# Weighing tiles after a step's last signs, and an epilogue split around the list, in a one-core graph attention kernel

## The edit

In TensorE's step the tiles of the step before are weighed behind all four chunks and behind `turn_slots`, instead of behind the second chunk. In the last step they are weighed behind the last `merge` and ahead of the last `turn_slots`. VectorE does `finish` and `invert` behind the list, at the end of its step, instead of ahead of the shortlist, and the last step's weights are made ahead of its list. ScalarE does `normalise` behind the fourth chunk in every step. With SUMS_LAG at 2.45, `tile_steps` moves tiles 11, 18, 19 and 24 to 27 one step later, and tiles 59 to 63 from steps 63, 64, 65, 66, 67 to steps 64, 65, 66, 67, 68.

```diff
--- before.py
+++ after.py
@@ -60,7 +60,7 @@
 GATHER_STEPS = 0.85
 INDEX_LAG = 2.3
 ROWS_LAG = -0.6
-SUMS_LAG = 2.05
+SUMS_LAG = 2.45
 PORTIONS = ((0, 4), (4, 6), (6, 8))
 STORES = tuple((t, t + OCTET) for t in range(0, 56, OCTET)) + ((56, 60), (60, 62), (62, 63), (63, 64))
 JB = 8
@@ -582,7 +582,7 @@
                         rectify_beside(k * CHUNKS + c)
                     if c == 0:
                         exponents_of(k - 1)
-                    if c == (2 if k < STEPS - 1 else 3):
+                    if c == CHUNKS - 1:
                         normalise_of(k - 2)
             for k in range(STEPS, last_step + 1):
                 exponents_of(k - 1)
@@ -721,15 +721,17 @@
                         spread_s1(0)
                     if c == 0 and k - 1 in number and units[number[k - 1]].split > 1:
                         merge(number[k - 1])
-                    if c == 1:
-                        for t in tiles(k - 1):
-                            weigh(t)
                 if k - 1 in number:
                     turn_slots(number[k - 1])
+                if k < STEPS - 1:
+                    for t in tiles(k - 1):
+                        weigh(t)
                 for t in tiles(k + 1):
                     if t % OCTET == 0 and t > 0:
                         spread_s1(t // OCTET)
             merge(len(units) - 1)
+            for t in tiles(STEPS - 2):
+                weigh(t)
             turn_slots(len(units) - 1)
             for k in range(STEPS - 1, last_step + 1):
                 for t in tiles(k):
@@ -1045,9 +1047,6 @@
                     place_unit(number[k - 1], listing)
                     if number[k - 1] == 0:
                         begin_tiles()
-                if not ends:
-                    finish_of(k - 2)
-                    invert_of(k - 1)
                 for t in tiles(k + 2):
                     if t % OCTET == 0 and t > 0:
                         part_s1(t // OCTET)
@@ -1056,16 +1055,17 @@
                         take_s1(t // OCTET)
                 if (k - u.first) % 2 == 1 or u.n == 1:
                     shortlist(k, u, listing)
-                if not ends:
-                    weights_of(k)
+                weights_of(k)
                 if k in number:
                     list_unit(number[k], listing)
                     if k == HEAD - 1:
                         begin_scores(setup)
+                if not ends:
+                    finish_of(k - 2)
+                    invert_of(k - 1)
             place_unit(number[STEPS - 1], listing)
             finish_of(STEPS - 3)
             invert_of(STEPS - 2)
-            weights_of(STEPS - 1)
             for k in range(STEPS, last_step):
                 logits_of(k)
                 finish_of(k - 2)
```

## What the kernel has to compute

```python
h = jnp.maximum(_layernorm(x, axis=-1), 0.0)          # x: (8192, 256) f32
h = h @ W1 + b1
e = leaky_relu((h @ a1)[:, None] + (h @ a2)[None, :] + b2, 0.2)
attention = softmax(where(adj > 0, e, -1e12), axis=1)  # adj: (8192, 8192) int32, very sparse
x = x + elu(attention @ h)
```

## The kernel as it stood

| | before |
|---|---|
| time, median of 3 runs | 905.42 us (905.01 to 906.88) |
| the profiled execution: its own time, span | 906.28 us, 904.4 us |
| PE busy | 623.8 us, 69% |
| DVE busy | 548.4 us, 61% |
| ACT busy | 598.4 us, 66% |
| POOL busy | 558.6 us, 62% |
| DMA, mean over the span | 373 GB/s |
| DMA busy share, 100 to 800 us | 1.01 to 1.02 in every stretch asked for |
| DMA busy share, 850 to 904.4 us | 0.28 |
| granted TensorE clock | 0.816 of full speed |
| chain of waits: largest lines | adj_sb<-adj 24%, PE L695 20%, DVE L838 7% |

### One profiled run, no edit

One profiled execution on the slowest core, in us unless ns is written; L12 is line 12 of the kernel. 1 busy time (PEld: TensorE's weight loads), 2 busy tenths in 40 slices (PEclk: granted clock), 3 DMA queues, 4 the chain that ended last, 5 costly groups with the idle time before them and its releaser, 6 DMA issues.

```text
span 904.4 us, 10522 instructions
## 1 busy us (share of the span) xinstructions
PE 623.8 (69%) x2690; PEld 392.5 (43%) x2728; DVE 548.4 (61%) x2490; ACT 598.4 (66%) x500; POOL 558.6 (62%) x570
## 2 busy tenths in 40 slices
PE   1888885474867667766786867767676676857475
PEld 1565662142544444543553434434443344524254
DVE  8888677453374746465465655474736665586833
ACT  2666567776767686777677777777777767777121
POOL 3222211677777777777757675747576677775642
PEclk9999998676878887877879786877868788787686
DMA  7999999999999999999999999999999999999821
GB/s 301 374 394 395 407 379 403 406 399 396 385 382 402 398 399 401 392 399 401 387 377 401 401 400 404 400 399 400 401 400 399 383 393 399 387 395 374 293 58 50
DMA packets 76734, 337.15 MB, mean 373 GB/s; under 512 B 15590, under 2 KB 29994, under 8 KB 43904
## 3 DMA queue, kind: packets, MB, share of 16 engines
q1 hardware_dynamic: 47664, 279.07, 78.5%
q0 software_dynamic: 29008, 57.39, 17.7%
HBM read 344.85 MB, written 16.81 MB: 400 GB/s over the span
## 4 chain that ended last, share of the span: by engine, by line
PE 30%; DMA 29%; DVE 25%; issue 7%; ACT 5%; POOL 4%; SPq 0%; POOLq 0%; DVEq 0%; ACTq 0%
DMA adj_sb<-adj 24%; PE ps L695 20%; DVE winners L838 7%; PE ps L654 5%; DMA x_sb<-x 4%; ACT signs L529 4%; POOL gathered L512 4%; DVE remaining L848 3%; PE ps L624 3%; DVE shortlists L845 2%; DVE exp_out L941 1%; DVE stats L749 1%; DVE x_sb L944 1%; DMA gathered<-table,index 1%; DVE slots L845 1%
## 5 line engine op out<-in xcount | busy, mean ns | idle before, releaser
L512 POOL DMA_INDIRECT gathered<-table,index x512 | 517.6, 1011 | 214.9 <-issue 153.6
L529 ACT ACTIVATE signs<-adj_sb,below 128x2048 bf16<-128x2048 int32 x256 | 508.7, 1999 | 137.4 <-DMA adj_sb<-adj 111.3
L695 PE MATMUL ps<-gathered,weights 128*128 128x258 f32 x1024 | 332.5, 496 | 87.7 <-DVE weights L925 77.3
L695 PEld LDWEIGHTS ps<-gathered,weights 128*128 128x128 f32 x1024 | 257.1, 257 | 174.7 <-issue 98.0
L838 DVE MAX8 winners<-ps 128x8 f32<-128x128 f32 x512 | 107.1, 281 | 202.2 <-PE ps L654 202.0
L654 PE MATMUL ps<-signs,scaled 128*64 128x512 bf16 (+2 forms) x1016 | 176.6, 416 | 74.0 <-ACT signs L529 73.4
L654 PEld LDWEIGHTS ps<-signs,scaled 128*64 128x64 bf16 (+2 forms) x1024 | 53.8, 109 | 157.9 <-ACT signs L529 102.2
L498 POOL DMA_DIRECT2D table<-gathered x32 | 22.8, 714 | 96.3 <-DVE s_cols L781 96.3
L624 PE MATMUL ps<-w_ext,gathered 128*128 128x258 f32 x256 | 63.3, 390 | 11.1 <-DVE s_cols L781 10.5
L555 ACT ACTIVATE exps<-logits,zero_col 128x64 f32<-128x64 f32 (+1 forms) x66 | 22.0, 338 | 63.5 <-DVE logits L909 63.4
L563 ACT ACTIVATE relu_out<-ps,recip 128x256 f32<-128x256 f32 x64 | 29.6, 463 | 45.5 <-DVE recip L936 45.3
(11 more groups left out here) (99 smaller groups left out, 441.1 us busy)
## 6 DMA issues: line engine op xcount, KB each, us to landing
adj_sb<-adj SPq DMA_DIRECT2D x256, 1024.0 KB, 13.1
table<-gathered POOLq DMA_DIRECT2D x32, 257.0 KB, 11.1
gathered<-table,index POOLq DMA_INDIRECT x512, 2.7
out<-x_sb SPq DMA_DIRECT2D x7, 1024.0 KB, 11.6
x_sb<-x POOLq DMA_DIRECT2D x13, 512.0 KB, 13.8
x_sb<-x SPq DMA_DIRECT2D x3, 512.0 KB, 8.1
out<-x_sb SPq DMA_DIRECT2D x1, 512.0 KB, 3.4
w_ext<-L_gnn_W SPq DMA_DIRECT2D x1, 256.0 KB, 3.7
```

Of the source, the lines that this page charges most:

```text
L512: pool.indirect_dma_start(out=gathered[:, t % RING, q, 0:ROW], out_offset=None, in_=table, in_offset=bass.IndirectOffsetOnAxis(ap=index[:, ...
L529: nc.scalar.activation(signs[:, n % SIGN_RING, :, :], adj_sb[:, n % ADJ_RING, :, :], ACT.Sign, bias=below[:, :]).then_inc(signs_done, 1)
L695: last = nc.tensor.matmul(out_ps[q], weights[:, q, i, :], gathered[:, t % RING, i, :], start=(i == 0), stop=(i == PAIRS - 1))
```

## On the chip

New time over old: 0.9929, so faster.

The kernel after takes 899.03 us (median of 8 runs, 895.58 to 902.69) against 905.21 us before (8 runs, 903.12 to 907.34). The ratio is 0.9929, with a 95% interval of 0.9907 to 0.9951.

The account below looks back on a forecast made before the run. Transfers of adj set the pace to about 754 us, then TensorE is on the chain. A 2.9 us upstream gain, 2.4 us with the gather pause repeated, was reckoned as 2.8 us: 902.6 us, range 898.5 to 907.5 us.

Parts of the forecast that it names:

- the hold that it named: In step 62 the last sign is ready at 829.08 us, but a weighing holds TensorE until 831.93 us and winners wait.
- 2.7 us from the stream: Over the last seven steps, chunks come back from 3.31 to 3.19 us each, about 22 x 0.12 = 2.7 us.
- a cost only: Step 62's tile, weighed behind the last merge, delays tile 61's gather to about 853.9 us: something is given back.
- The middle stays bound by the transfers: Up to about 754 us adj transfers set the pace, 3.19 us per chunk; no gain expected there.
- The two last lists keep this gain without adding to it: At the end the two last lists chain on VectorE and pass on the upstream gain, taken as 2.9 us.
- The order of the gathers: Behind the last merge and weighing, three tiles are gathered in one run from about 853.9 us, 31.2 us, to about 885 us.
- The pause of 1.6 us in the gathers: In the final gathers, the 1.6 us pause seen before might repeat, leaving a gain of 2.4 us.
- The forecast's last number: The gain for the whole kernel was finally reckoned as 2.8 us, giving 902.6 us.
- From its landing to the end the order is the same: From tile 62's landing, some 3 to 4 us earlier than 880.6 us, the order to the end is unchanged.
- The strongest way to the other side: Late weighing delays merges by up to 5 us; lists push back last winners, ending near 908 us; chance of slower 0.22.

## Afterwards

### Why the prediction was right, and which of its steps failed

The kernel became faster by 0.71% (interval 0.49% to 0.93%), 899.03 us against 905.21 us. The forecast was 902.6 us, in the range of 898.5 to 907.5 us: a gain of 2.8 us, where 6.2 us were measured. The direction was right, and so was the hold that it named, a weighing on TensorE ahead of VectorE's winners. That the time fell into the range, 0.5 us above its lower end, was partly luck: the term of which the gain was made, 2.7 us from the stream of `adj`, is not there, and what stood in its place was not in the sum.

- **Main cause.** Before, a weighing of 5.6 us stood on TensorE between a step's second and third chunk, ahead of packing that the winners need. In step 62 the last sign was ready at 826.0 us and the winners started at 832.98 us, 6.9 us later; now it is 2.5 us. In step 63 it was 8.9 us and is 4.3 us. The last list ends 4.8 us earlier, and from the last sign to its end it is 17.2 us in place of 21.8 us. These 4.6 us are the greater part of the 6.8 us between the two profiled executions; 2.0 us lie behind the list. With the new order in the last seven steps only, and tiles 59 to 63 one step later in the schedule, the gain was all there (ratio 0.9912).
- **The new place is needed in this order, and it is not enough.** With the weighing put back between the chunks and all else new, the gain was gone (ratio 1.0007), but mostly in another way: TensorE waited 5.95 us for ScalarE, ScalarE up to 9.5 us for VectorE, and the last sign came 11.3 us later. Moved alone, the weighing gave nothing (ratio 0.9998), though the last winners started 2.3 us earlier. With the new order from step 57 on but the old schedule it was nothing as well (0.9996). With the weighing moved, the last step's new order, the later normalise and the later schedule, but finish and invert ahead of the shortlist as before, it was 0.9942. What is shown is thus the gain of a set, made in the last seven steps. How it divides among the parts is open, and so is whether the schedule and the last step's order alone would give some of it, for this was not tried.
- **The last step.** The prediction took the last step's new order for a cost only. From the last list's end to the end it was 46.8 us before and 47.5 us with the weighing moved alone, and 43.6 to 44.8 us in the four kernels with the last step and the schedule of the kernel after. Part of this goes with the schedule: with tiles 58 and 59 both in step 63, as before, two tiles are weighed in one run behind the last list.
- **"The middle stays bound by the transfers": right.** The last sign starts at 835.61 us against 835.85 us, and the kernel with steps 0 to 56 as before kept the whole gain.
- **The step that failed: 2.7 us from the stream in the last seven steps.** The prediction took the sign that starts at 827.08 us for step 62's last, 22 chunks behind the one at 754.16 us, which made 3.31 us a chunk. Three more signs follow it before the stream ends, so it is step 63's first, 23 chunks behind, and the pace is 3.17 us, that of the middle. There was no loss in the stream to win back. What was there instead is the winners' wait behind signs that were ready, 5.5, 3.7, 6.2, 5.4, 6.9 and 8.9 us in steps 58 to 63, now 1.2, 0.7, 2.4, 0.7, 2.5 and 4.3 us. The sum had no term for it, though it named the hold. Its size at the last list's end is 4.6 us, against the 2.9 us of the forecast. ScalarE's last three signs before the change:

```profile
831.37 3.88 ACT L529 ACTIVATE signs<-adj_sb,below 128x2048 bf16<-128x2048 int32 x2
...
835.85 2.00 ACT L529 ACTIVATE signs<-adj_sb,below 128x2048 bf16<-128x2048 int32 x1 [0.60 <-DMA adj_sb<-adj]
```

- **"The two last lists keep this gain without adding to it": they added nothing and kept most.** The winners of step 62 start 6.2 us earlier and the last list ends 4.8 us earlier. The 1.4 us between them went at step 62's list, for whose merge VectorE now waits 2.62 us instead of 0.29 us.
- **The order of the gathers: right.** The gather of tile 61 was forecast for 853.9 us, behind the last merge and the weighing, and started at 852.99 us. Tile 62's logits were forecast 3 to 4 us earlier and came 5.2 us earlier, the 4.8 us of the list among them. The pause of 1.6 us in the gathers that was reckoned with did not come back. The forecast's last number was not worked out: 3 to 4 us less a pause of 1.6 us are 1.4 to 2.4 us, and it reckoned with 2.8 us.
- **"From its landing to the end the order is the same": the order is, the length is not.** From tile 62's logits to the end it was 23.8 us and is 22.2 us. Its last two weighings took 12.8 us at granted clocks of 0.59 and 0.57 and now take 11.0 us at 0.68 and 0.70. The Trainium skill, "TensorE: Matmul & The Clock Gate", under "HAM oscillation — how this bites in real kernels", has the array's clock fall back to half rate across waits for transfers. The trace agrees: in the weighing behind the wait for tile 62's rows the clock is 0.59 before and 0.68 after, and in the weighing ahead of that wait it is 1.00 in both. Why it fell less after the change is open.
- **The strongest way to the other side** was that late weighings delay the merges and the lists push back the winners, to about 908 us. Its first half came about in small in the kernel after, the 2.3 us more of waiting for step 62's merge, and did not take the gain. Two of the trial kernels met its like in full. With the weighing between the chunks and finish and invert behind the list, TensorE waited 5.95 us for ScalarE's normalise. With tile 59 in step 63, its weights waited 5.40 us ahead of the last list, and the whole gain was gone. The Trainium skill, "PSUM — Partial Sum Buffer", under "Engine vs sequencer instructions", says that ScalarE's and VectorE's queues are strictly first in, first out and that matmuls run in program order. The trace agrees: the list behind those weights needed nothing of them, had its shortlists merged at 847.3 us, and started at 852.9 us.

### What to carry to other kernels

Where engines run fixed programs, ask of every piece of work what stands behind it in its queue and is already ready; a filler belongs behind the step's last input, where the other engine is busy with its answer. Such an order is a set: the producer's place, the consumer's place and the schedule have to move together, and the last five tiles one step too early in the schedule cost here as much as the whole change gave. When a stretch of a stream is priced by counting its items, count them from the stream's end as well.

### What the runs showed of the hardware

- The same 16 matmuls of 128x258 took 3.73 us at a granted clock of 1.00 and up to 6.5 us at 0.57. In the three kernels with tiles 58 and 59 both in step 63, where two tiles were weighed in one run behind the last list (before, the weighing moved alone, the new order from step 57 on with the old schedule), the last two weighings took 12.6 to 12.9 us; in four with single weighings there they took 10.8 to 11.1 us. In the eighth, with the last step's weighing ahead of the last merge, TensorE was busy with them for 8.0 us at a granted clock of 1.00. Why was not tried.
- A gather's issue recurs every 1.30 us (1.00 us and 0.30 us idle). Behind the first gather of tile 62 there was a pause of 1.89 us in four kernels, in all of which this gather had itself waited for a weighing; in the other four, the kernel after among them, tile 61's gathers ran straight into tile 62's and there was none. Its cause was not tried.
